# One gather in 56 replaced by 128 one-row DMAs from SyncE, and the last two tiles of each window summed as two F32R parts

## The chip, the cores and the metric

One core of a Trainium2 chip runs one program. The metric is the device time of the whole program in microseconds. The kernel before takes 4029.43 us in the median of three runs (4026.69 to 4031.82).

## The reference

Two GIN layers over a graph of 12,500 nodes and 200,000 edges sorted by destination, then a residual and a layer norm:

```python
def _gin_agg(h, src, dst, eps, n_nodes):
    agg = jax.ops.segment_sum(h[src], dst, num_segments=n_nodes)
    return (1.0 + eps) * h + agg
...
h = _gin_agg(x, src, dst, eps1, n)
h = jax.nn.relu(h @ W1a + b1a)
h = jax.nn.relu(h @ W1b + b1b)
h = _gin_agg(h, src, dst, eps2, n)
h = jax.nn.relu(h @ W2a + b2a)
out = h @ W2b + b2b
...
x = _layernorm(x + _L0_gnn_ref(x, edge_index, ...), axis=-1)
```

All numbers are float32. A row of the first layer's table has 256 values (1 KB), one of the second layer's has 512 (2 KB).

## The kernel before, in words

Edges are cut into tiles of 128 and windows of 14 tiles. Four windows are a round of 56 tiles. Each layer has 28 rounds (`ROUNDS`), so 112 windows and 1568 gathers; the program's `layer` loop runs twice, and within a layer the first round is written out and a loop runs the other 27.

GpSimd (`gather_window`, L369 to L383) issues one indirect DMA for each tile: 128 rows of the table, picked by `src_idx`, to one slot of the ring `rows`, which holds two windows. Before each of a window's four groups of tiles (`GROUPS`, L50) it waits until TensorE has summed the same group two windows earlier. TensorE (`sum_window`, L462) waits for each tile's landing and multiplies a one-hot matrix by the tile, which adds the rows to their destination nodes in PSUM (L475). A fifteenth product per window (L469) takes in the last tile of the window before, since a node may lie across the cut. In layer 1 (the first) TensorE runs, per half round, a transpose, one window, two dense products (L499), one window and the last product (L522). In layer 2 it runs one window, a transpose, one window and the last product. VectorE builds the one-hot matrices (L699), adds the node's own row (`window_z`, L747) and in layer 2 the layer norm (`result_half`, L752 to L777). ScalarE copies transposes and applies the relus.

SyncE (SP) issues everything else, in one fixed order per round (`round_steps`, L338 to L352): the indices of windows 0 and 1 of the round (`round_loads`: each waits until TensorE has summed the same window a round ago), the stores of the second half of two rounds ago, the indices of windows 2 and 3, four loads of own rows (`own_load`), the stores of the first half of the last round, and in layer 2 four loads for the residual. Each own load, residual load and store first reads its node number from SBUF to a register with `value_load` (L258, L292), with a bounds check, and waits in order.

"Layer 1" and "layer 2" stand here for the code's `layer == 0` and `layer == 1`.

Of the kernel before, what the change touches and what calls it, by code (L numbers as in the profile page):

```python
# [31 lines left out]
I32 = mybir.dt.int32  # L32
ALU = mybir.AluOpType
# [5 lines left out]
P = 128  # L39
# [10 lines left out]
GROUPS = [[(0, 4), (4, 8), (8, 11), (11, TILES)], [(0, 3), (3, 6), (6, 10), (10, TILES)]]  # L50
NG = len(GROUPS[0])
RING = 2 * TILES
EARLY = 2
# [19 lines left out]
def build(nc, x, src, dst, src_tiles, dst_tiles, w1a, b1a, w1b, b1b, w2a, b2a, w2b, b2b, eps1, eps2, out):  # L73
    ctx = ExitStack()
    with ctx:
# [16 lines left out]
        onehot = sb("onehot", [P, 2, 1 + TILES, P])  # L92
# [82 lines left out]
        rows_landed = [sem(f"rows_landed{t}") for t in range(RING)]  # L175
        onehot_built = sem("onehot_built")
        groups_summed = sem("groups_summed")
        shared_used = sem("shared_used")
        rel_ready = sem("rel_ready")
        z_done = sem("z_done")  # L180
# [11 lines left out]
        stored = sem("stored")  # L192
# [20 lines left out]
        CREDIT = 2 * NG  # L213
        def groups_after(w):
            return w * NG + NG + CREDIT
# [12 lines left out]

        block_ctx = ctx.enter_context(nc.Block())

        @block_ctx.sync
        def _(sp):
# [7 lines left out]

            for j in range(EARLY):
                load_src(j, j)
# [11 lines left out]

            def load_nodes(tile, F, tab, v, windows, layer, loaded):
# [25 lines left out]
            def store_windows(q, windows, layer):  # L281

                done, to = (b_read, hidden) if layer == 0 else (staged_done, out)
                for j in windows:
                    sp.wait_ge(done, q * WINS + j + 1 - layer * N_WIN)
                    sp.nop(nofuse=True)
                    if not (layer == 0 and first_store[0]):
                        sp.wait_ge(stored, (q * WINS + j) * 16)
                    first_store[0] = False  # L290
                    sp.nop(nofuse=True)
                    node = sp.value_load(base_i[0:1, bass.ds(q * WINS + j - layer * N_WIN, 1)],  # L292
                                         min_val=0, max_val=N_NODES)
                    sp.dma_start(to[bass.ds(node, P), :], staged[:, j, 0:F_RES[layer]]).then_inc(stored, 16)

            first_store = [True]
            for layer in range(2):
                F = F_TAB[layer]
                r0 = layer * ROUNDS
                round_loads(r0, layer, True, (0, 1))  # L300
                if layer:
                    store_windows(ROUNDS - 2, (2, 3), 0)
                round_loads(r0, layer, True, (2, 3))
                if layer:
                    store_windows(ROUNDS - 1, range(WINS), 0)
                    sp.wait_ge(stored, 16 * N_WIN)
                    sp.wait_ge(z_done, r0 * WINS)
                    sp.nop(nofuse=True)
# [45 lines left out]
                round_steps(r0 + 1, True)  # L354
                with sp.Fori(r0 + 2, r0 + ROUNDS) as r:
                    round_steps(r, False)
# [3 lines left out]
            store_windows(2 * ROUNDS - 2, (2, 3), 1)  # L360

            sp.wait_ge(z_done, 2 * N_WIN - 1)
            load_nodes(resid, F_OUT, x, 2 * N_WIN - WINS, (2, 3), 1, resid_loaded)
            store_windows(2 * ROUNDS - 1, range(WINS), 1)
            sp.wait_ge(stored, 16 * 2 * N_WIN)

        @block_ctx.gpsimd
        def _(pool):
            def gather_window(layer, w, j, r):  # L369

                pool.wait_ge(src_loaded[j], 16 * r + 16)
                for g, (t0, t1) in enumerate(GROUPS[layer]):

                    pool.wait_ge(groups_summed, w * NG + g + 1)  # L374
                    if g == NG - 1:
                        pool.nop(nofuse=True)  # L376
                        pool.wait_ge(shared_used, w + 1 - layer)
# [19 lines left out]
            for layer in range(2):  # L397
                F = F_TAB[layer]
                if layer:
                    pool.wait_ge(stored, 16 * N_WIN)  # L400
# [25 lines left out]
                with pool.Fori(first + 1, first + ROUNDS) as r:  # L426
                    for j in range(WINS):
                        gather_window(layer, r * WINS + j, j, r)

        @block_ctx.tensor  # L430
        def _(pe):
            pe.sem_inc(groups_summed, CREDIT)
            pe.sem_inc(shared_used, 2)
# [15 lines left out]
            for layer in range(2):  # L449
# [12 lines left out]
                def sum_window(w, j, r, bank_waits=True, shared=True):  # L462
# [4 lines left out]
                    if shared:  # L467
                        slot = ((j + 1) % 2) * TILES + TILES - 1
                        nc.tensor.matmul(into, onehot[:, j % 2, 0, :], rows[:, slot, 0:F],  # L469
                                         start=True, stop=False).then_inc(shared_used, 1)  # L470
                    for t0, t1 in GROUPS[layer]:
                        for t in range(t0, t1):
                            slot = (j % 2) * TILES + t
                            pe.wait_ge(rows_landed[slot], 16 * (2 * r + j // 2 + 1))
                            mm = nc.tensor.matmul(into, onehot[:, j % 2, 1 + t, :], rows[:, slot, 0:F],  # L475
                                                  start=(t == 0 and not shared), stop=(t == TILES - 1))
                        mm.then_inc(groups_summed, 1)
# [49 lines left out]
                for j in range(WINS):  # L527
# [8 lines left out]
                    sum_window(r0 * WINS + j, j, r0, bank_waits=(layer == 1 or j >= 2), shared=(j > 0))  # L536
# [20 lines left out]
        def _(act):  # L557
# [11 lines left out]
            for layer in range(2):  # L569
                r0 = layer * ROUNDS  # L570

                def copy_transposes(h):
# [17 lines left out]
                def copy_products(h, j0, reused=True):  # L590
                    if reused:
                        act.wait_ge(stored, 16 * (h * HALF - HALF))
                    for j in range(HALF):
                        act.wait_ge(b_ready, h * HALF + j + 1)
# [13 lines left out]
                first_h = layer * 2 * ROUNDS  # L608
                if layer == 0:
                    copy_transposes(first_h)  # L610
                    act.wait_ge(weights_in, 16 * 8)
                    relu_products(first_h)
                    copy_products(first_h, 0, reused=False)
                else:
                    copy_transposes(first_h)
                    normalize(first_h, 0)
                with act.Fori(r0 + 1, r0 + ROUNDS) as r:
                    for h, j0 in ((2 * r - 1, 2), (2 * r, 0)):
                        j = 2 - j0
                        if layer == 0:  # L620
                            copy_transposes(h)
                            relu_products(h)
                            copy_products(h, j0)
                        else:
                            copy_transposes(h)
# [3 lines left out]
                if layer == 0:  # L629
                    relu_products(h)  # L630
                    copy_products(h, 2)
# [4 lines left out]
        def _(dve):  # L636
# [67 lines left out]
            for layer in range(2):  # L704
# [47 lines left out]
                def result_half(h, j0, resid_at):  # L752

                    dve.wait_ge(stored, 16 * (h * HALF - HALF))
                    for j in range(HALF):
                        v = h * HALF + j
# [21 lines left out]

                def sums(r, j, reused=True):

                    w = r * WINS + j
                    if reused or j:
# [8 lines left out]
                if layer:  # L791
                    result_half(2 * r0, 0, resid_batches(r0))
                with dve.Fori(r0 + 1, r0 + ROUNDS) as r:
                    sums(r, 0)
                    sums(r, 1)
                    if layer:
                        result_half(2 * r - 1, 2, resid_batches(r))
                    sums(r, 2)
                    sums(r, 3)
                    if layer:  # L800
                        result_half(2 * r, 0, resid_batches(r))
                if layer:
                    result_half(2 * (r0 + ROUNDS) - 1, 2, 16 * N_WIN)
# [31 lines left out]
```

## Time and profile before

| | |
|---|---|
| median of three runs | 4029.43 us |
| the profiled execution, and its span | 4036.0 us, 4034.2 us |
| granted TensorE clock, mean | 0.991 |
| busy: TensorE matmul | 3739.7 us (93%) |
| busy: GpSimd | 3000.1 us (74%) |
| busy: VectorE, ScalarE | 1032.5 us (26%), 476.0 us (12%) |

The page's busy time of GpSimd leaves out the gap between two gathers. SyncE has no line there, as DMA-issuing and register instructions are not counted as busy; its issues are seen in the timeline and in the views of single lines.

### The profile page before, as it was taken

Reading aid. Unit: us, or ns where it says so; the run is one execution under the profiler, and the core shown is the slowest. Engines: PE = TensorE matmul, PEld = TensorE weight load, DVE = VectorE, ACT = ScalarE, POOL = GpSimd, SP = SyncE. Lnnn points to the kernel's source line nnn. Section 1 sums busy time; section 2 is a strip of 40 time slices with the busy share of each in tenths; the row PEclk is TensorE's granted clock in tenths of the full one; section 3 lists DMA queues with packets and bytes.
Section 4 is the critical chain, followed back from the end, with each engine's and each line's share of the span. In section 5 each row is a group of like instructions: output and inputs, shape, how many; then the busy total and the mean of one; then the engine's idle time right before and its main releaser. Section 6 shows DMA issues by size and latency. Waiting matters only on the chain.

```text
span 4034.2 us, 45896 instructions
## 1 busy us (share of the span) xinstructions
PE 3739.7 (93%) x12100; PEld 2161.5 (54%) x12100; DVE 1032.5 (26%) x4357; ACT 476.0 (12%) x1010; POOL 3000.1 (74%) x3145
## 2 busy tenths in 40 slices
PE   5999999999999999999989999999999999999998
PEld 4666666666666666666634444444444444444443
DVE  3221222222122222212113223332322333232232
ACT  0111111111111111111100000000000000000001
POOL 6777777777777777777567777777777777777775
PEclk9999999999999999999999999999999999999999
DMA  5444444444444444444377787877778787877876
GB/s 155 123 124 130 126 130 126 130 123 124 130 126 132 126 130 123 124 130 126 99 217 236 234 246 232 247 233 241 237 236 243 233 248 232 242 237 235 243 233 176
DMA packets 350353, 727.96 MB, mean 180 GB/s; under 512 B 125970, under 2 KB 169602, under 8 KB 350332
## 3 DMA queue, kind: packets, MB, share of 16 engines
q0 software_dynamic: 200704, 616.76, 52.5%
q1 hardware_dynamic: 145898, 107.82, 8.6%
q10 hardware_dynamic: 3730, 3.15, 0.2%
q8 instruction: 7, 0.11, 0.0%
q14 instruction: 14, 0.11, 0.0%
HBM read 683.43 MB, written 44.04 MB: 180 GB/s over the span
## 4 chain that ended last, share of the span: by engine, by line
POOL 57%; issue 18%; PE 18%; DMA 4%; POOLq 1%; ACT 1%; DVE 0%; SPq 0%; ACTq 0%; DVEq 0%
POOL rows L381 57%; PE a_ps L499 9%; PE sum_ps L475 7%; DMA rows<-in_x,src_idx 3%; PE b_ps L522 1%; POOLq L374 1%; DMA rows<-hidden,src_idx 1%; PE sum_ps L469 0%; ACT aT L587 0%; DMA before_cut<-in_dst 0%; POOLq L378 0%; DMA dst_idx<-in_dst_tiles 0%; SPq L250 0%; PE b_ps L520 0%; POOLq L376 0%
## 5 line engine op out<-in xcount | busy, mean ns | idle before, releaser
L475 PE MATMUL sum_ps<-rows,onehot 128*128 128x256 f32 (+1 forms) x6272 | 2252.9, 500 | 198.6 <-DMA rows<-in_x,src_idx 117.8
L381 POOL DMA_INDIRECT rows<-hidden,src_idx x1568 | 1498.1, 955 | 514.8 <-issue 473.1
L381 POOL DMA_INDIRECT rows<-in_x,src_idx x1568 | 1500.7, 957 | 486.8 <-issue 449.4
L475 PEld LDWEIGHTS sum_ps<-rows,onehot 128*128 128x128 f32 x6272 | 1131.0, 190 | 1281.3 <-DMA rows<-hidden,src_idx 495.4
L747 DVE SCALAR_TENSOR_TENSOR z<-own,own_scale,sum_ps 128x256 f32<-128x256 f32 (+1 forms) x224 | 137.4, 614 | 2706.8 <-PE sum_ps L475 2518.1
L699 DVE TENSOR_SCALAR onehot<-iota,dst_rel 128x128 f32<-128x128 f32 x3375 | 697.5, 298 | 8.0
L499 PE MATMUL a_ps<-aT,w1b_s 128*128 128x256 f32 x1792 | 401.7, 382 | 31.6 <-ACT aT L587 31.6
L522 PE MATMUL b_ps<-w2a_s,hT 128*128 128x512 f32 x896 | 393.8, 592 | 0.6 <-ACT hT L587 0.6
L499 PEld LDWEIGHTS a_ps<-aT,w1b_s 128*128 128x128 f32 x1792 | 335.9, 190 | 97.5 <-ACT aT L587 54.1
L522 PEld LDWEIGHTS b_ps<-w2a_s,hT 128*128 128x128 f32 x896 | 170.2, 190 | 191.3 <-issue 187.5
L522 PE MATMUL b_ps<-w2b_s,hT 128*128 128x256 f32 x896 | 225.0, 394 | 0.0
L499 PE MATMUL a_ps<-zT,w1a_s 128*128 128x256 f32 x896 | 217.9, 399 | 0.7 <-ACT zT L577 0.7
L499 PEld LDWEIGHTS a_ps<-zT,w1a_s 128*128 128x128 f32 x896 | 176.9, 203 | 34.9 <-ACT zT L577 1.0
L522 PEld LDWEIGHTS b_ps<-w2b_s,hT 128*128 128x128 f32 x896 | 162.1, 191 | 55.2 <-issue 37.5
L587 ACT ACTIVATE aT<-a_ps,b1a_s 128x256 f32<-128x256 f32 x224 | 106.3, 474 | 644.5 <-PE a_ps L499 644.5
L469 PE MATMUL sum_ps<-rows,onehot 128*128 128x256 f32 (+1 forms) x444 | 180.0, 487 | 0.0
L580 ACT ACTIVATE hT<-t_ps,b2a_s 128x256 f32<-128x256 f32 x224 | 94.2, 471 | 618.5 <-PE t_ps L488 618.5
L600 ACT ACTIVATE std<-var_eps 128x2 f32<-128x2 f32 x56 | 11.4, 203 | 1196.0 <-DVE var_eps L770 1196.0
L595 ACT ACTIVATE staged<-b_ps 128x512 f32<-128x512 f32 x112 | 66.9, 597 | 685.2 <-PE b_ps L522 685.2
L587 ACT ACTIVATE hT<-a_ps,b1b_s 128x256 f32<-128x256 f32 x224 | 106.2, 474 | 327.1 <-PE a_ps L499 327.1
L488 PEld LDWEIGHTS t_ps<-ident,z 128*128 128x128 f32 x672 | 78.6, 141 | 103.8 <-issue 58.0
L488 PE MATMUL t_ps<-ident,z 128*128 128x128 f32 x672 | 112.6, 283 | 22.8 <-ACT hT L580 22.2
(58 smaller groups left out, 498.4 us busy)
## 6 DMA issues: line engine op xcount, KB each, us to landing
hidden<-staged SPq DMA_DIRECT2D x112, 256.0 KB, 2.6
own<-hidden SPq DMA_DIRECT2D x112, 256.0 KB
rows<-in_x,src_idx POOLq DMA_INDIRECT x1568, 2.8
rows<-hidden,src_idx POOLq DMA_INDIRECT x1568, 3.8
own<-in_x SPq DMA_DIRECT2D x112, 128.0 KB
resid<-in_x SPq DMA_DIRECT2D x112, 128.0 KB, 3.6
out<-staged SPq DMA_DIRECT2D x112, 128.0 KB, 3.4
dst_idx<-in_dst_tiles SPq DMA_DIRECT2D x225, 7.5 KB
```

What stands on the lines that cost most here:

```text
L374: pool.wait_ge(groups_summed, w * NG + g + 1)
L381: pool.indirect_dma_start(out=rows[:, slot, 0:F_TAB[layer]], out_offset=None, in_=table[layer][0:N_NODES, :], in_offset=bass.IndirectOffse ...
L469: nc.tensor.matmul(into, onehot[:, j % 2, 0, :], rows[:, slot, 0:F], start=True, stop=False).then_inc(shared_used, 1)
L475: mm = nc.tensor.matmul(into, onehot[:, j % 2, 1 + t, :], rows[:, slot, 0:F], start=(t == 0 and not shared), stop=(t == TILES - 1))
L488: mm = nc.tensor.transpose(into[:, j * P:(j + 1) * P], z[:, j0 + j, k * P:(k + 1) * P], ident[:, :])
L499: mm = nc.tensor.matmul(a_ps[:, m % 2, 0:NODES_H], w[:, k, m * P:(m + 1) * P], inT[:, k, :], start=(k == 0), stop=(k == blocks - 1))
L522: mm = nc.tensor.matmul(into, hT[:, k, j * P:(j + 1) * P], w_last[layer][:, k, :], start=(k == 0 and layer == 0), stop=(k == MB - 1))
L580: nc.scalar.activation(hT[:, k, :], t_ps[:, k % 2, 0:NODES_H], ACT.Relu, bias=b2a_s[:, k:k + 1]).then_inc(t_read, 1)
L587: nc.scalar.activation(to[:, m, :], a_ps[:, m % 2, 0:NODES_H], ACT.Relu, bias=bias[:, m:m + 1]).then_inc(a_read, 1)
L595: nc.scalar.activation(staged[:, j0 + j, :], b_ps[:, j, :], ACT.Copy).then_inc(b_read, 1)
L699: nc.vector.tensor_scalar(onehot[:, slot, t, :], iota[:, :], dst_rel[:, slot, t:t + 1], None, ALU.is_equal).then_inc(onehot_built, 1)
L747: nc.vector.scalar_tensor_tensor(out=z[:, j, 0:F], in0=own[:, j, 0:F], scalar=own_scale[:, layer:layer + 1], in1=sum_ps[:, j % 2, 0:F], op ...
```

## The change

- `GROUPS` puts the last two tiles of a window (12 and 13) first in GpSimd's order and last in TensorE's. They are split: ScalarE copies each piece to `high` (F32R) and once more to PSUM (`split_high`), VectorE subtracts that from the rows to give `low` (`split_low`), and TensorE multiplies the one-hot matrix, now F32R, by `high` and by `low`. The product with the tile of the window before is split as well. So three float32 products of 15 per window become six F32R products.
- In all rounds but the first of each layer, tile 11 of window 3 is no longer gathered by GpSimd. SP issues 128 DMAs of one row each to `fetched`, in four parts of 32 (`fetch_chunk`). Ahead of each part 32 addresses are loaded to registers from `fetch_at`, which VectorE computes at the start of its round from indices that SP loads (`load_fetch_idx`). TensorE waits for eight semaphores before that tile's product.
- SP's order is new: indices of windows 2 and 3, the wait for `fetch_at_ready`, part 0, own loads, store 0, part 1, store 1, in layer 2 the residual loads, the next round's fetch indices and the indices of its windows 0 and 1, part 2, store 2, part 3, store 3.
- SP's node numbers are loaded several at a time without the run-time bounds check, and `stored` becomes one semaphore per window of a round.

```diff
-GROUPS = [[(0, 4), (4, 8), (8, 11), (11, TILES)], [(0, 3), (3, 6), (6, 10), (10, TILES)]]
+SPLIT_0 = TILES - 2
+GROUPS = [[(SPLIT_0, TILES), (0, 4), (4, 8), (8, SPLIT_0)]] * 2
+SPLIT = [1, 1]
+PIECE = 512
...
+FETCH_J, FETCH_T = WINS - 1, TILES - 3
+ROWS_SEM = 16
+SP_CHUNKS = (32, 32, 32, 32)
...
-        onehot = sb("onehot", [P, 2, 1 + TILES, P])
+        onehot = sb("onehot", [P, 2, 1 + TILES, P], F32R)
+        fetched = sb("fetched", [P, F_HID])
+        fetch_idx = sb("fetch_idx", [1, P], I32)
+        fetch_at = sb("fetch_at", [1, P], I32)
+        high = sb("high", [P, 2, SPLIT_T * F_HID], F32R)
+        low = sb("low", [P, 2, SPLIT_T * F_HID], F32R)
...
+        def fetch_rows(eng, kind, p0, n, layer):
+
+            row = F_TAB[layer] * 4
+            flat = table[layer].bitcast(U8).rearrange("n f -> (n f)")
+            starts = load_regs(kind, fetch_at[0:1, p0:p0 + n], (N_NODES - 1) * row,
+                               "each row's DMA checks its own address in the table")
+            for p, at in enumerate(starts, start=p0):
+                eng.dma_start(fetched[p:p + 1, 0:F_TAB[layer]].bitcast(U8),
+                              flat[bass.ds(at, row)].rearrange("(o b) -> o b", o=1)
+                              ).then_inc(fetch_landed[p // ROWS_SEM], 16)
...
-                for j in windows:
-                    node = sp.value_load(base_i[0:1, bass.ds(v + j - layer * N_WIN, 1)],
-                                         min_val=0, max_val=N_NODES)
+                for j, node in zip(windows, node_regs(v + windows[0] - layer * N_WIN, len(windows))):
                     sp.dma_start(tile[:, j % WINS, 0:F], tab[bass.ds(node, P), :]).then_inc(loaded, 16)
...
-                def round_steps(r, first):
-                    round_loads(r, layer, False, (0, 1))
-                    if not first:
-                        store_windows(r - 2, (2, 3), layer)
+                def round_steps(r, last=False):
                     round_loads(r, layer, False, (2, 3))
+                    sp.wait_ge(fetch_at_ready, r - layer)
+                    sp.nop(nofuse=True)
+                    fetch_chunk(0)
                     sp.wait_ge(z_done, r * WINS)
                     sp.nop(nofuse=True)
                     own_load(r, layer)
-                    store_windows(r - 1, (0, 1), layer)
+                    store_windows(r - 1, (0,), layer)
+                    fetch_chunk(1)
+                    store_windows(r - 1, (1,), layer)
                     if layer:
...
+                    if not last:
+                        load_fetch_idx(r + 1, layer)
+                        round_loads(r + 1, layer, False, (0, 1))
+                    fetch_chunk(2)
+                    store_windows(r - 1, (2,), layer)
+                    fetch_chunk(3)
+                    store_windows(r - 1, (3,), layer)
...
+                        if fetched_tile and j == FETCH_J and t == FETCH_T:
+                            continue
                         pool.indirect_dma_start(out=rows[:, slot, 0:F_TAB[layer]], out_offset=None, in_=table[layer][0:N_NODES, :],
...
+                            if fetched_tile and j == FETCH_J and t == FETCH_T:
+                                for landed in fetch_landed:
+                                    pe.wait_ge(landed, 16 * ROWS_SEM * (r - layer))
+                                mm = nc.tensor.matmul(into, onehot[:, j % 2, 1 + t, :].bitcast(F32), fetched[:, 0:F],
+                                                      start=False, stop=False)
+                                continue
...
+                    for g in range(n_split):
+                        pe.wait_ge(low_done, pieces_before(w, layer) + pieces_to(layer, g) + LOW_CREDIT)
+                        for t in range(*groups[g]):
+                            for n, tile in enumerate((high, low)):
+                                last = n == 1 and g == n_split - 1 and t == groups[g][1] - 1
+                                mm = nc.tensor.matmul(into, onehot[:, j % 2, 1 + t, :],
+                                                      part(tile, layer, j, t, t + 1), start=False, stop=last)
...
                 with dve.Fori(r0 + 1, r0 + ROUNDS) as r:
+                    dve.wait_ge(fetch_idx_in, 16 * (r - layer))
+                    nc.vector.tensor_scalar(fetch_at[:, :], fetch_idx[:, :], float(F * 4), None, ALU.mult
+                                            ).then_inc(fetch_at_ready, 1)
                     sums(r, 0)
```

## Rows read from the trace of the kernel before

**Rows 1.** Head of the page: span, then busy us, share and instructions by engine.
```profile
span 4034.2 us, 45896 instructions
...
PE 3739.7 (93%) x12100; PEld 2161.5 (54%) x12100; DVE 1032.5 (26%) x4357; ACT 476.0 (12%) x1010; POOL 3000.1 (74%) x3145
```

**Rows 2.** Page part 5: line, engine, operation xcount | busy us, mean ns | idle before, releaser.
```profile
L381 POOL DMA_INDIRECT rows<-hidden,src_idx x1568 | 1498.1, 955 | 514.8 <-issue 473.1
...
L595 ACT ACTIVATE staged<-b_ps 128x512 f32<-128x512 f32 x112 | 66.9, 597 | 685.2 <-PE b_ps L522 685.2
```

**Rows 3.** Waits of GpSimd, whole run: total us, times, longest us.
```profile
POOL rows L381 <- issue: 922.5, 3026, 0.3
POOL rows L381 <- PE sum_ps L475: 39.2, 106, 7.2
```

**Rows 4.** One round of layer 2: busy us and count by engine, clock, DMA share, GB/s.
```profile
3001.30:3071.70 70.40, 67.81 (x178) 29.82 (x176) 21.50 (x87) 5.95 (x14) 53.33 (x57) 1.00 0.80 239
```

**Rows 5.** Timeline of SyncE, start of a round of layer 1: start us, us, line.
```profile
792.33 0.33 SPq L235 DMA_DIRECT2D src_idx<-in_src_tiles  x1
792.75 0.39 SPq L239 DMA_DIRECT2D dst_idx<-in_dst_tiles  x1
794.24 3.79 SPq L260 DMA_DIRECT2D own<-in_x  x4
```

**Rows 6.** Timeline of SyncE, a round of layer 2.
```profile
3001.30 0.35 SPq L235 DMA_DIRECT2D src_idx<-in_src_tiles  x1
...
3018.38 0.33 SPq L235 DMA_DIRECT2D src_idx<-in_src_tiles  x1
...
3071.71 0.35 SPq L235 DMA_DIRECT2D src_idx<-in_src_tiles  x1
```

**Rows 7.** Views of lines L258 and L260: ns min/median/max, first and last start.
```profile
L258 SPq FUSED_REGOPS  x648: 37/152/159, 38.0 to 3992.1; - x162
L258 SPq TENSOR_LOAD <-base_i x336: 262/268/323, 37.7 to 3991.8; - x168
...
L260 SPq DMA_DIRECT2D own<-in_x x112: 332/336/373, 38.8 to 1928.7; - x112
L260 SPq MOVE own<-hidden x112: 29/29/29, 2026.8 to 3941.7; - x112
```

**Rows 8.** Views of lines L245 and L567: a 125-row load, and a one-row load (ScalarE).
```profile
L245 SPq DMA_DIRECT2D z<-in_dst x1: 288/288/288, 2.1 to 2.1; - x1
...
L567 ACTq DMA_DIRECT2D b2b_s<-in_L_gnn_b2b x1: 3437/3437/3437, 41.8 to 41.8; - x1
```

**Rows 9.** Timeline of layer 2 from the end of window 3: all engines.
```profile
3018.09 0.69 PE L520 MATMUL b_ps<-b2b_s,ones 1*128 1x256 f32 x2
...
3023.95 12.18 PE L475 MATMUL sum_ps<-rows,onehot 128*128 128x512 f32 x28
...
3025.14 0.16 DVE L775 SCALAR_TENSOR_TENSOR shift<-meanvar,rstd 128x2 f32<-128x2 f32 x1
...
3035.97 0.60 PE L488 MATMUL t_ps<-ident,z 128*128 128x128 f32 x4
...
3037.56 1.03 PE L469 MATMUL sum_ps<-rows,onehot 128*128 128x512 f32 x2
```

**Rows 10.** Timeline of TensorE in layer 1: a window's sum without waits.
```profile
891.85 6.21 PE L475 MATMUL sum_ps<-rows,onehot 128*128 128x256 f32 x28
897.89 7.03 PE L522 MATMUL b_ps<-w2a_s,hT 128*128 128x512 f32 x16
```

**Rows 11.** DMA view, 1000 us of layer 2; last line: the same of layer 1.
```profile
q0 software_dynamic: 63492, 208.12, 70.3%
q1 hardware_dynamic: 40797, 30.39, 9.7%
...
resid<-in_x SPq DMA_DIRECT2D x56, 128.0 KB, 3.7
...
src_idx<-in_src_tiles SPq DMA_DIRECT2D x57, 7.0 KB, 1.8
```

More of the change, by code:

```diff
@@ L32 @@
 I32 = mybir.dt.int32
+U8 = mybir.dt.uint8
 ALU = mybir.AluOpType
@@ L175, in build @@
         rows_landed = [sem(f"rows_landed{t}") for t in range(RING)]
+        fetch_idx_in = sem("fetch_idx_in")
+        fetch_at_ready = sem("fetch_at_ready")
+        fetch_landed = [sem(f"fetch_landed{k}") for k in range(P // ROWS_SEM)]
         onehot_built = sem("onehot_built")
@@ L191, in build @@
         shift_ready = sem("shift_ready")
-        stored = sem("stored")
+        stored = [sem(f"stored{j}") for j in range(WINS)]
         dve_step = sem("dve_step")
@@ L213, in build, with pieces_before, pieces_to, high_bank @@
         CREDIT = 2 * NG
+        LOW_CREDIT = 2 * max(PER_WIN)
+        def pieces_before(w, layer):
+            return w * PER_WIN[layer] + layer * N_WIN * (PER_WIN[0] - PER_WIN[1])
+        def pieces_to(layer, g):
+            return sum(PIECES[layer][:g + 1])
+        def high_bank(layer, n):
+            return t_ps[:, 1, :] if layer == 0 else a_ps[:, n % 2, :]
+        HIGH_BANKS = [1, 2]
+        def piece_tiles(layer):
+            for g in range(SPLIT[layer]):
+                t0, t1 = GROUPS[layer][g]
+                for t in range(t0, t1, PIECE_T[layer]):
+                    yield t, t + PIECE_T[layer]
+        def part(tile, layer, j, t0, t1):
+            F = F_TAB[layer]
+            return tile[:, j % 2, (t0 - SPLIT_0) * F:(t1 - SPLIT_0) * F]
         def groups_after(w):
@@ L227, in load_flag, with gathers_to, stores, load_regs @@
             return eng.value_load(general_i[0:1, 0:1], min_val=0, max_val=1)
+        def gathers_to(j, t, r, layer, first_round):
+            if (j % 2) * TILES + t != FETCH_SLOT:
+                return 2 * r + j // 2 + 1
+            return r + 1 + layer + (0 if first_round and j < FETCH_J else 1)
+        STORE_CREDIT = 16
+        def stores(r):
+            return 16 * r + STORE_CREDIT
+        def load_regs(kind, ap, most, reason):
+            return nc.values_load_multi_w_load_instructions(
+                ap, [kind], min_val=0, max_val=most, skip_runtime_bounds_check_because=reason)[1]
+        def fetch_rows(eng, kind, p0, n, layer):
[7 more added lines that the diff above has]
+                              ).then_inc(fetch_landed[p // ROWS_SEM], 16)
         block_ctx = ctx.enter_context(nc.Block())
@@ L239, in load_dst @@
                 sp.dma_start(dst_idx[:, j, :], dst_tiles[:, bass.ds(w * TILES, 1 + TILES)]).then_inc(dst_loaded[j], 16)
+            for j in range(WINS):
+                sp.sem_inc(stored[j], STORE_CREDIT)
             for j in range(EARLY):
@@ L299, in _ @@
                 r0 = layer * ROUNDS
[L300 to L303, printed above, removed]
+                round_loads(r0, layer, True)
                 if layer:
                     store_windows(ROUNDS - 1, range(WINS), 0)
-                    sp.wait_ge(stored, 16 * N_WIN)
+                    for j in range(WINS):
+                        sp.wait_ge(stored[j], stores(ROUNDS))
                     sp.wait_ge(z_done, r0 * WINS)
@@ L399, in _ @@
                 if layer:
-                    pool.wait_ge(stored, 16 * N_WIN)
+                    for j in range(WINS):
+                        pool.wait_ge(stored[j], stores(ROUNDS))
                 with pool.If(general):
@@ L467, in sum_window @@
                     if shared:
[L468 to L471, printed above, removed]
+                        for n, tile in enumerate((high, low)):
+                            mm = nc.tensor.matmul(into, onehot[:, j % 2, 0, :], part(tile, layer, j + 1, TILES - 1, TILES),
+                                                  start=(n == 0), stop=False)
@@ L472, in sum_window @@
+                        mm.then_inc(shared_used, 1)
+                    n_split = SPLIT[layer]
+                    groups = GROUPS[layer]
+                    for t0, t1 in groups[n_split:]:
                         for t in range(t0, t1):
                             slot = (j % 2) * TILES + t
-                            pe.wait_ge(rows_landed[slot], 16 * (2 * r + j // 2 + 1))
-                            mm = nc.tensor.matmul(into, onehot[:, j % 2, 1 + t, :], rows[:, slot, 0:F],
-                                                  start=(t == 0 and not shared), stop=(t == TILES - 1))
+                            if fetched_tile and j == FETCH_J and t == FETCH_T:
[4 more added lines that the diff above has]
+                                continue
+                            pe.wait_ge(rows_landed[slot], 16 * gathers_to(j, t, r, layer, not fetched_tile))
+                            mm = nc.tensor.matmul(into, onehot[:, j % 2, 1 + t, :].bitcast(F32), rows[:, slot, 0:F],
+                                                  start=(t == groups[n_split][0] and not shared), stop=False)
+                        mm.then_inc(groups_summed, 1)
@@ L570, in _, with split_high @@
                 r0 = layer * ROUNDS
+                def split_high(w, j, r):
+                    act.wait_ge(groups_summed, groups_after(w) - 2 * NG)
+                    act.wait_ge(shared_used, w + 1 - layer)
+                    slot = (j % 2) * TILES
+                    form = "p (t f) -> p t f"
+                    for n, (t0, t1) in enumerate(piece_tiles(layer)):
+                        for t in range(t0, t1):
+                            act.wait_ge(rows_landed[slot + t], 16 * (2 * r + j // 2 + 1))
+                        here = rows[:, slot + t0:slot + t1, 0:F_TAB[layer]]
+                        nc.scalar.activation(part(high, layer, j, t0, t1).rearrange(form, t=t1 - t0), here, ACT.Copy
+                                             ).then_inc(high_done, 1)
+                        act.wait_ge(low_done, pieces_before(w, layer) + n + 1 - HIGH_BANKS[layer] + LOW_CREDIT)
+                        nc.scalar.activation(high_bank(layer, n).bitcast(F32R).rearrange(form, t=t1 - t0), here, ACT.Copy
+                                             ).then_inc(high_done, 1)
                 def copy_transposes(h):
@@ L777, in result_half, with split_low @@
                     dve.wait_ge(shift_ready, n + 1)
+                def split_low(w, j):
+                    slot = (j % 2) * TILES
+                    form = "p (t f) -> p t f"
+                    for n, (t0, t1) in enumerate(piece_tiles(layer)):
+                        dve.wait_ge(high_done, (pieces_before(w, layer) + n + 1) * 2)
+                        nc.vector.tensor_tensor(
+                            part(low, layer, j, t0, t1).rearrange(form, t=t1 - t0),
+                            rows[:, slot + t0:slot + t1, 0:F],
+                            high_bank(layer, n).rearrange(form, t=t1 - t0),
+                            ALU.subtract).then_inc(low_done, 1)
                 def sums(r, j, reused=True):
                     w = r * WINS + j
+                    split_low(w, j)
                     if reused or j:
```

96 lines of the change are left out of this document (62 added, 34 removed).

## The prediction, made before the changed kernel ran

> **What bounds the kernel now.** I read the page's head first [rows 1]. TensorE stands at 93% and GpSimd at 74%, and one would take TensorE for the bound. The costliest groups [rows 2] and GpSimd's waits [rows 3] say otherwise. A gather is 0.955 us, and nearly every one of the 3136 starts some 0.30 us after the last for no other reason than "issue" (922.5 us in 3026 times); on TensorE it waits 39.2 us in the whole run. The wait and the work make one gather in 1.257 us. A round has 56 gathers, 56 x 1.257 = 70.4 us, and that is what lies between the same SP issue in two rounds (3071.71 - 3001.30 = 70.41 us) [rows 6]. So GpSimd's rate of gathers sets both layers: 56 rounds x 70.4 = 3942 us of 4034.2. TensorE is only close behind. In layer 2 the last product and a window run without a wait from 3018.09 to 3035.97, 17.9 us; the next transpose takes 1.6 us (to 3037.56), and the second window, 15 products at 12.18 / 14 = 0.87 us, another 13.0: 32.5 us of the half round's 35.2 [rows 9]; of the 70.40 us round it counts 67.81 as busy [rows 4] since a starved matmul is still counted.
>
> **GpSimd's part of the change.** 27 rounds in each layer lose one gather: 54 x 1.257 = 68 us at most, if nothing else comes to set the round. A round would be 55 x 1.257 = 69.1 us. That is the whole gain on offer: 1.7%.
>
> **The split tiles.** Each window gets two copies of ScalarE and one subtraction of VectorE in layer 1, four and two in layer 2, each over 512 columns. A 512-column copy of ScalarE takes 0.597 us [rows 2], so 2.4 us of ScalarE in a window of 17.6 us, on an engine at 12%; VectorE, at 26%, takes about as much for half as many. TensorE needs the result only at the window's end, 11 us after it starts, and that hides it. If that cover is gone the window ends up to 2.4 us late, which GpSimd's lead of most of a window (it gathers to a ring of two) takes up. No row shows an F32R product. A float32 one is two records and takes 6.21 / 14 = 0.44 us in layer 1 [rows 10], 12.18 / 14 = 0.87 us in layer 2 [rows 9]. If F32R takes a quarter, three products of a window save half (0.65 and 1.3 us per window); if it takes the full price, they cost 1.3 and 2.6 us more. I take the quarter. It moves TensorE, not the bound, so it enters the sum with 0, and with -2 us for the shorter tails after the last gather of the two layers.
>
> **SP's part, which decides.** SP now has a cycle. Part 0 may not start before TensorE has read the last round's `fetched` (the indices of window 3 wait for its sum), and TensorE can't sum tile 11 of window 3 before all 128 rows are in. Everything that SP issues between lies in this cycle, in order.
>
> One row's DMA, c: an issue is 0.332 to 0.336 us here [rows 7], and from one to the next with a register move between (792.33 to 792.75) 0.42 us, so 0.09 us beside the issue itself [rows 5]. The shortest issue of a large load is 0.288 us, of 125 rows [rows 8]. That brackets c between 0.378 and 0.423; a single row has less to describe, so I take 0.40: 128 x 0.40 = 51.2 us. The only one-row load of the trace stood 3.4 us in its issue [rows 8], behind bias loads of 4-byte elements on its queue; it is a far upper bound, and shows that such an issue can back up.
>
> One part's registers, L: a load of one value takes 0.268 us, a register move 0.029 us [rows 7]. No row shows 32 at once. The lower end is 0.27 us (one trip for all), the upper 32 x 0.268 = 8.6 us. I take one trip and a move for each further register, 0.268 + 31 x 0.029 = 1.17 us, 4.7 us for four parts, as the nearest rows for a register write are moves.
>
> The rest of the cycle in layer 1: indices of window 3, 1.05 us (792.33 to 793.14, and 0.24 for the wait and register work ahead [rows 5]); own loads, 3.79 us before, without three single loads and four checks (0.15 us each [rows 7]) some 2.6; stores 0, 1 and 2 with their waits and a load each, 1.0 apiece, 3.0; fetch indices 0.45; two pairs of index loads 1.9; then landing of the last rows 2.0 (1.8 us in layer 1 for small loads [rows 11]), TensorE's tile 11 and four F32R products 0.9, and semaphores 0.4. Sum 12.3. With 51.2 and 4.7 it is 68.2 us, just below 69.1: GpSimd stays the bound, and 27 x 1.26 = 34 us are gained.
>
> In layer 2 three terms are larger. The addresses come from VectorE after `result_half`, which needs the last product: from the end of window 3 (3018.09) to `shift` (3025.14 + 0.16) are 7.2 us [rows 9], with the multiplication 7.6 instead of 1.05. The residual loads add 2.4. Landing takes 3.7 us [rows 11] less the 0.3 of its issue, and TensorE's part 1.7. Sum 23.4, with 51.2 and 4.7 it is 79.3 us. That is 8.9 us over the 70.4 of before, 27 x 8.9 = 240 us. GpSimd then waits for slots, through TensorE, in every round.
>
> Sum: 4034.2 - 34 + 240 - 2 = 4238 us of span; the execution lies 1.8 us over its span, 4240, and the median of the runs 6.6 us below the profiled one: 4233 us.
>
> Code length: the loop grows by some 400 instructions of SP. 
>
> **Rivals.**
> 1. SP keeps up in both layers (the other side). It needs 128c + 4L under 48.0 us, so that layer 2's cycle is under 71.4: c = 0.366 at L = 0.27, or 0.338 at 1.17. The 0.288 us issue speaks for it (0.288 + 0.09 = 0.378 is nearly there), as does the single descriptor; every loop issue at 0.33 speaks against it. Fully met it gives 4029.4 - 68 - 2 = 3960 us.
> 2. A register costs as much in a group as alone. L = 8.6: layer 1 has 12.3 + 51.2 + 34.3 = 97.8, layer 2 108.9 us; 27 x (27.4 + 38.5) = 1780, so 5810 us. With half the single price for each further one, L = 0.27 + 31 x 0.134 = 4.4, it is 27 x (10.8 + 21.7) = 878 and 4905 us; with a quarter, L = 2.3, it is 4450. For it: the only load row is dear, nine moves' worth. Against: nothing in the rows shows that the trip is paid per register. The Trainium skill (Runtime: NRT & Kernel Launch, Instruction fetch mechanics) gives about 200 ns per register even in bulk; by that L would be 6.4, the cycles 89 and 100 us, and the time, as an estimate from that page, 5340 us. No row here shows it.
> 3. The rows go to one DMA engine and load it. Layer 2 moves 208.12 MB in 70.3% of 16 engines' 1000 us [rows 11], which is 0.11 us for a 2 KB row; 128 rows would be 14 us in 70, on top of the 80% that the engines show: it would be full, and gathers land late or the issue backs up as in [rows 8]. At 5% of layer 2 it is +95 us if nothing else binds: 4120, and with a queue that backs up far more. [...]
> 4. F32R at the full price: layer 2's half round 32.5 + 2 x 2.6 = 37.7 us of TensorE, 75.4 per round, 4029 - 34 + 27 x 5.0 = 4130 us.
>
> **How the numbers follow.** Forecast, SP sets layer 2's round and perhaps slightly layer 1's, 4045 to 4450 us: 0.40. Rival 1: 0.25, of which nearly all is under 4021. A near tie (4021 to 4037) where its two halves meet: 0.05. Rival 2: 0.22, of which 0.09 lies below 4905. Rivals 3 and 4: 0.08. Two changes of 0.2% (8 us) are about what a measurement of this kernel can tell apart, so faster 0.25, same 0.05, slower 0.70. The forecast's own range is 4045 to 4450. Both bounds of the unknown load can't be in a range of eight in ten; it goes from 3955 to 4905, up to half the single price per register, and leaves out some 0.15 above and 0.03 below.
>
> **What would show it.** In SP's timeline of the changed kernel: the start-to-start time of two row DMAs (0.40), the length of a 32-register load (1.2), and how long SP waits before the indices of window 3. If SP waits there, GpSimd still sets the round (69.1); if it doesn't, SP does. GpSimd's gap should stay at 0.30 us in layer 1, and show waits on TensorE in layer 2 of some 10 us per round; TensorE's wait for `fetched` shows as a wait on a DMA ahead of tile 11 of window 3. An F32R product in layer 2 should take near 0.2 us. The prediction is wrong first in c (0.01 us is 1.3 us per round, 35 us in layer 2) and L (1 us is 4 us per round and 108 us per layer that SP sets).

## The result, and the profile after

The changed kernel takes 4244.68 us in the median (four runs, 4228.83 to 4265.18) against 4029.4 of before: 1.0537 times as long, with a 95% interval of 1.0491 to 1.0584. The profiled execution took 4240.81 us, its span 4239.1. The forecast was 4233 us.

The head and parts 2 and 5 of the page after (engine, busy us, share, instructions; then slices; then the costliest groups) answer to [rows 1] and [rows 2]:

```profile
span 4239.1 us, 61054 instructions
...
PE 3677.2 (87%) x12100; PEld 2275.6 (54%) x12100; DVE 1252.6 (30%) x4747; ACT 818.8 (19%) x1682; POOL 2936.0 (69%) x3091
...
POOL 6777777777777777774776666666666666666663
PEclk9999999999999999998988898888889898998888
...
SPq 33%; POOL 25%; PE 18%; issue 17%; DMA 5%; DVE 2%; ACT 0%; POOLq 0%; ACTq 0%; DVEq 0%
...
L476 POOL DMA_INDIRECT rows<-hidden,src_idx x1541 | 1465.1, 951 | 774.3 <-issue 470.9
L476 POOL DMA_INDIRECT rows<-in_x,src_idx x1541 | 1469.5, 954 | 481.2 <-issue 450.2
```

The second half of the run is where it differs. GpSimd stays at "7" through layer 1 and falls to "6" in layer 2, TensorE's granted clock falls with it, and SP's queue now leads the chain that ended last (33%). Before, it had no weight there:

```profile
POOL 57%; issue 18%; PE 18%; DMA 4%; POOLq 1%; ACT 1%; DVE 0%; SPq 0%; ACTq 0%; DVEq 0%
```

The gathers of layer 1 have the idle time of before (481.2 us against 486.8); those of layer 2 have 774.3 against 514.8.

The busy time of 1000 us in each layer after (columns: us, then PE, PEld, DVE, ACT, POOL busy with counts, clock, DMA share, GB/s), to be read beside [rows 4]:

```profile
500.00:1500.00 1000.00, 927.00 (x3704) 673.59 (x3703) 259.12 (x1059) 215.94 (x433) 757.77 (x795) 0.97 0.45 130
2500.00:3500.00 1000.00, 838.10 (x2198) 437.14 (x2196) 333.26 (x1201) 176.93 (x375) 653.29 (x688) 0.88 0.70 210
```

795 gathers against 688. In layer 1, 1000 us / 795 is 1.258 us a gather, the rate of before, and 55 of them make a round of 69.2 us. In layer 2, 1000 / 688 x 55 is 79.9 us. So 27 x (70.4 - 69.2) = 32 us were gained and 27 x (79.9 - 70.4) = 256 us lost, which with the 4034.2 us of before is 4258; the measured span is 19 us less, which I don't assign (the stretch between the layers, the ends and the first rounds are what is left).

Where layer 2's rounds went, in the waits of GpSimd, of TensorE and of SP's queue in the same stretch:

```profile
POOL rows L476 <- issue: 191.1, 626, 0.4
POOL rows L476 <- DVE low L927: 150.0, 33, 7.4
...
PE sum_ps L577 <- DMA fetched<-hidden: 87.8, 12, 8.0
...
SPq L425 <- DVE fetch_at L950: 91.8, 12, 9.7
SPq L351 <- PE sum_ps L589: 0.2, 1, 0.2
```

GpSimd waits 150 us for slots; before, 1.8 us in such a stretch was all that it waited for TensorE. TensorE waits some 7.3 us a round for the fetched rows. And SP has one wait per round, for the addresses, 7.7 us; it has none left for the indices of windows 2 and 3, so it is late everywhere else. In layer 1 SP still waits for TensorE ahead of those indices, some 5 us a round, so there GpSimd sets the round. The line of GpSimd before (layer 2), and that of SP after (layer 1):

```profile
POOL rows L381 <- PE sum_ps L475: 1.8, 6, 0.3
```

```profile
SPq L351 <- PE sum_ps L589: 71.6, 17, 6.8
```

The end of one such cycle in the timeline of all engines (start us, us, engine, line):

```profile
3099.83 4.49 SPq L302 DMA_DIRECT2D fetched<-hidden  x13
3105.39 0.38 SPq L370 DMA_DIRECT2D out<-staged  x1
3106.84 2.05 PE L577 MATMUL sum_ps<-fetched,onehot 128*128 128x512 f32 x2 [7.69 <-DMA fetched<-hidden]
3107.90 1.42 PE L589 MATMUL sum_ps<-high,onehot 128*128 128x512 f32 x1
...
3111.38 0.38 SPq L316 DMA_DIRECT2D dst_idx<-in_dst_tiles  x1
3111.67 3.78 PE L636 MATMUL b_ps<-w2b_s,hT 128*128 128x256 f32 x8
...
3116.25 2.00 PE L636 MATMUL b_ps<-w2b_s,hT 128*128 128x256 f32 x8
```

The last row is issued at 3104.3. TensorE has it 2.5 us later, needs 3.7 us for tile 11 and the split products, then 7.4 us until the last product is through and the next window starts (3110.52 to 3117.89; 5.0 us before the change), after which VectorE makes the layer norm and the addresses; part 0 of the next round starts with its register load at 3121. This cycle, from part 0 to part 0, is 82.1 us long, 2 us over the mean. Tile 11 and the first product of eight records (3.78 us) run at the lower clock (granted 0.50, that is 1.2 GHz), the second of eight (2.00 us) at the full one (1.00, 2.4 GHz). TensorE had been idle for 7.69 us ahead of tile 11. The granted clock of the two stretches (third number from the end), and the same eight records before the change, 1.99 us:

```profile
3106.90:3115.30 8.40, 8.40 (x16) 4.77 (x16) 0.75 (x1) 0.00 (x0) 6.36 (x7) 0.50 0.78 231
3116.30:3120.00 3.70, 3.70 (x15) 2.70 (x15) 1.53 (x7) 0.20 (x1) 2.79 (x4) 1.00 0.70 208
```

```profile
3018.71 1.99 PE L522 MATMUL b_ps<-w2b_s,hT 128*128 128x256 f32 x8
```

### The profile page after: what moved, and what is told of

Same layout as the page of the kernel before. It is cut to its first block, busy times and chain, and to the rows that moved or that the text cites. A ratio compares the mean times of both kernels' runs of the same rounds, so it can differ in the third digit from the quotient of the medians.

```text
span 4239.1 us, 61054 instructions
## 1 busy us (share of the span) xinstructions
PE 3677.2 (87%) x12100; PEld 2275.6 (54%) x12100; DVE 1252.6 (30%) x4747; ACT 818.8 (19%) x1682; POOL 2936.0 (69%) x3091
## 3 DMA queue, kind: packets, MB, share of 16 engines
q1 hardware_dynamic: 159830, 118.49, 9.3%
## 4 chain that ended last, share of the span: by engine, by line
SPq 33%; POOL 25%; PE 18%; issue 17%; DMA 5%; DVE 2%; ACT 0%; POOLq 0%; ACTq 0%; DVEq 0%
POOL rows L476 25%; SPq L302 21%; SPq L292 7%; PE b_ps L636 5%; PE a_ps L613 5%; PE sum_ps L581 4%; SPq L341 2%; DMA rows<-in_x,src_idx 2%; DMA fetched<-hidden 2%; PE sum_ps L589 2%; PE sum_ps L577 1%; PE b_ps L634 1%; SPq L370 1%; SPq L312 1%; SPq L316 0%
## 5 line engine op out<-in xcount | busy, mean ns | idle before, releaser
L476 POOL DMA_INDIRECT rows<-hidden,src_idx x1541 | 1465.1, 951 | 774.3 <-issue 470.9
L581 PE MATMUL sum_ps<-rows,onehot 128*128 128x256 f32 (+1 forms) x5268 | 1849.7, 499 | 147.2 <-DMA rows<-in_x,src_idx 110.1
L476 POOL DMA_INDIRECT rows<-in_x,src_idx x1541 | 1469.5, 954 | 481.2 <-issue 450.2
L581 PEld LDWEIGHTS sum_ps<-rows,onehot 128*128 128x128 f32 x5268 | 981.5, 193 | 916.1 <-issue 569.5
L841 DVE TENSOR_SCALAR onehot<-iota,dst_rel 128x128 fp32r<-128x128 f32 x3375 | 691.9, 297 | 8.0
L927 DVE TENSOR_TENSOR low<-rows,t_ps 128x512 fp32r<-128x512 f32 x112 | 77.0, 687 | 1047.5 <-ACT t_ps L699 1047.5
L589 PE MATMUL sum_ps<-high,onehot 128*128 128x256 f32 (+1 forms) x448 | 237.1, 538 | 127.8 <-DVE low L927 127.7
L636 PE MATMUL b_ps<-w2b_s,hT 128*128 128x256 f32 x896 | 308.9, 505 | 0.0
L577 PE MATMUL sum_ps<-fetched,onehot 128*128 128x256 f32 (+1 forms) x108 | 70.7, 747 | 186.9 <-DMA fetched<-hidden 186.9
L696 ACT ACTIVATE high<-rows 128x512 fp32r<-128x512 f32 x336 | 208.2, 620 | 38.1 <-DMA rows<-hidden,src_idx 38.1
L589 PEld LDWEIGHTS sum_ps<-high,onehot 128*128 128x128 f32 x448 | 101.8, 227 | 202.4 <-DVE low L927 170.0
L927 DVE TENSOR_TENSOR low<-rows,a_ps 128x512 fp32r<-128x512 f32 x224 | 151.3, 686 | 192.9 <-ACT a_ps L699 192.7
```

What stands on the lines that cost most here:

```text
L577: mm = nc.tensor.matmul(into, onehot[:, j % 2, 1 + t, :].bitcast(F32), fetched[:, 0:F], start=False, stop=False)
L581: mm = nc.tensor.matmul(into, onehot[:, j % 2, 1 + t, :].bitcast(F32), rows[:, slot, 0:F], start=(t == groups[n_split][0] and not shared), ...
L589: mm = nc.tensor.matmul(into, onehot[:, j % 2, 1 + t, :], part(tile, layer, j, t, t + 1), start=False, stop=last)
L636: mm = nc.tensor.matmul(into, hT[:, k, j * P:(j + 1) * P], w_last[layer][:, k, :], start=(k == 0 and layer == 0), stop=(k == MB - 1))
L696: nc.scalar.activation(part(high, layer, j, t0, t1).rearrange(form, t=t1 - t0), here, ACT.Copy).then_inc(high_done, 1)
L841: nc.vector.tensor_scalar(onehot[:, slot, t, :], iota[:, :], dst_rel[:, slot, t:t + 1], None, ALU.is_equal).then_inc(onehot_built, 1)
```

## The experiments

Each is compared with the kernel before on the same chip. Its median was 4024.89 us for the split alone, the fetched tile in layer 1 alone, the addresses earlier and TensorE kept busy, and 4022.04 us for the other three. The changed kernel was not run on these chips again; its 4244.68 us stand against 4029.4, so a difference between two versions of different groups is uncertain by some 3 to 7 us.

**The split alone.** The fetched tile is taken out; SP's new order stays.

```diff
-                        if fetched_tile and j == FETCH_J and t == FETCH_T:
-                            continue
...
-                    fetch_chunk(0)
```

> The split of the last two tiles alone, with the changed kernel's order of SyncE but without the fetched tile (GpSimd gathers all 56 tiles again). Theory A (SyncE's cycle around the fetched tile makes layer 2 longer): without the fetch GpSimd sets both layers at 70.4 us a round, 4010 to 4035 us in all. Theory B (the split's copies on ScalarE and VectorE, for whose result TensorE waits 138 us in 1000 us of layer 2, make it longer): layer 2 stays near 79 us a round, 4150 us or more.

Measured: 4023.47 us, 0.9997 (0.9987 to 1.0006). The split and the reordered queue cost nothing and gain nothing, as Theory A has it. TensorE gets quicker (920.92 us busy in 1000 us of layer 2, 962.62 before) and GpSimd still sets the round, with 795 gathers:

```profile
2500.00:3500.00 1000.00, 920.92 (x2496) 416.72 (x2494) 379.33 (x1335) 201.48 (x428) 757.99 (x795) 1.00 0.79 238
```

Its F32R products of one window in TensorE's timeline, at the full clock (start us, us):

```profile
3012.41 0.79 PE L571 MATMUL sum_ps<-high,onehot 128*128 128x512 f32 x1
3013.04 0.39 PE L571 MATMUL sum_ps<-low,onehot 128*128 128x512 f32 x1
3013.27 0.40 PE L571 MATMUL sum_ps<-high,onehot 128*128 128x512 f32 x1
3013.50 0.40 PE L571 MATMUL sum_ps<-low,onehot 128*128 128x512 f32 x1
```

The 138 us of Theory B added two waits that overlap, 60.4 us of the products and 77.6 us of their weight loads; in the changed kernel TensorE itself waited 60.4 us for `low`.

**The fetched tile alone.** No split, the groups of before.

```diff
-GROUPS = [[(SPLIT_0, TILES), (0, 4), (4, 8), (8, SPLIT_0)]] * 2
+GROUPS = [[(0, 4), (4, 8), (8, 11), (11, TILES)], [(0, 3), (3, 6), (6, 10), (10, TILES)]]
...
-                    split_low(w, j)
```

> The fetched tile alone, without the split: float32 products throughout, the old groups, tile 11 now ahead of tiles 12 and 13. SyncE's order is that of the changed kernel. Theory A: SyncE's cycle sets layer 2 with or without the split; TensorE's part behind the rows is 3 float32 products (2.6 us) instead of one and four F32R (1.7 to 1.9), so about 1 us more a round, 4225 to 4290 us. Theory B (the split's work or its waits make the round long): 4150 us or less.

Measured: 4246.48 us, 1.0551 (1.0535 to 1.0567). The whole loss is there without the split. In layer 2 TensorE waits 119.7 us in 1000 for the fetched rows, the clock of that stretch is 0.92, and GpSimd starts 687 gathers in it (688 in the changed kernel):

```profile
PE sum_ps L573 <- DMA fetched<-hidden: 119.7, 13, 11.1
```

```profile
2500.00:3500.00 1000.00, 844.89 (x2169) 401.22 (x2167) 268.82 (x1086) 72.90 (x175) 652.78 (x687) 0.92 0.70 211
```

The extra 1 us that I gave the three float32 products isn't seen; what I wrote is thus met in the total, not shown in that term.

**The fetched tile in layer 1 alone.** The skips of GpSimd and TensorE, SP's row DMAs and loads of indices, and VectorE's addresses are all made conditional on the layer.

```diff
-                        if fetched_tile and j == FETCH_J and t == FETCH_T:
+                        if layer == 0 and fetched_tile and j == FETCH_J and t == FETCH_T:
```

> The fetched tile in layer 1 alone; layer 2 gathers all 56 tiles and SyncE issues no row there; the split stays in both. Theory A: layer 1 keeps its gain of some 32 us, layer 2 is back at 70.4 us a round, 3990 to 4005 us. Theory B: 4150 us or more.

Measured: 3995.43 us, 0.9921 (0.9905 to 0.9938). Layer 1 keeps its gain, layer 2 is back: 29 us off 4024.9, for the 34 of the forecast's sum. This version is faster than the kernel before and than the changed one.

**The addresses earlier.** VectorE multiplies the next round's indices right after its last window sum, ahead of the layer norm.

```diff
                     sums(r, 3)
+                    addresses(r + 1)
                     if layer:
                         result_half(2 * r, 0, r, resid_batches(r))
```

> One thing moved: VectorE computes the next round's addresses right after its last window sum, ahead of the layer norm of that half, so SyncE needn't wait for the last product and the norm. Theory A: the wait of 7.6 to 10.5 us leaves SyncE's cycle in layer 2, which falls from 79.9 to about 70 us; GpSimd (69.1 us) and SyncE are then level; 3965 to 4010 us in all. Theory B, or a theory by which the row DMAs or their landing are the limit: no more than 1% below the changed kernel, 4200 to 4245 us.

Measured: 4029.27 us, 1.0007 (0.9997 to 1.0016), so 215 us of the change's loss are gone with one multiplication moved (SP's loads and the semaphore counts are fitted to it). It is not the 3965 to 4010 that I expected. The waits of SP's queue in the 1000 us stretch of layer 2, and the timeline of the end of one round:

```profile
SPq L351 <- PE sum_ps L592: 2.0, 4, 1.1
```

```profile
2999.92 0.33 SPq L312 DMA_DIRECT2D src_idx<-in_src_tiles  x1
...
3054.12 10.70 SPq L302 DMA_DIRECT2D fetched<-hidden  x32
3065.84 0.39 SPq L370 DMA_DIRECT2D out<-staged  x1
3070.15 0.35 SPq L312 DMA_DIRECT2D src_idx<-in_src_tiles  x1
3070.60 0.38 SPq L316 DMA_DIRECT2D dst_idx<-in_dst_tiles  x1
3071.65 0.33 SPq L312 DMA_DIRECT2D src_idx<-in_src_tiles  x1
```

SP waits for next to nothing any more. Its own order takes 71.7 us (2999.92 to 3071.65), and that is now the round, 2.6 us over GpSimd's 69.1. Two items in it were larger than I had counted: the jump at the end of the loop (3066.23 to 3070.15, 3.9 us between two issues, with no wait worth the name; in layer 1 the same gap is 0.75 us), which in the changed kernel had been hidden behind landing and TensorE, and the register loads.

**Four issues off SP.** On top of the last one, ScalarE issues the residual loads of layer 2.

```diff
-                        load_nodes(resid, F_OUT, x, (r - 1) * WINS, range(2, 2 + WINS), layer, resid_loaded)
...
+                            if j == 0:
+                                nodes = load_regs(mybir.EngineType.Activation,
...
+                                    act.dma_start(resid[:, k % WINS, 0:F_OUT], x[bass.ds(node, P), :]
+                                                  ).then_inc(resid_loaded, 16)
```

> As addr_early, and in layer 2 ScalarE issues the four residual loads of a round instead of SyncE (they took 2.4 us of SyncE's order with their register load). In addr_early SyncE issued without a pause in layer 2 (it waited 2.0 us in 1000) and its round was 71.9 us. Theory A (SyncE's own issue time is the round): 71.9 - 2.4 = 69.5 us in layer 2, 4029 - 65 = 3964 us, 3955 to 3980. If another limit (landing, GpSimd behind VectorE, ScalarE's four issues in the way of the split copies) holds the round: 4000 us or more.

Measured: 3957.47 us, 0.9840 (0.9827 to 0.9853). This is the fastest version, and 64.6 us under its pair, of the 68 that GpSimd's part allows. GpSimd's waits in layer 2, and the same 1000 us of it:

```profile
POOL rows L474 <- issue: 232.6, 763, 0.3
POOL rows L474 <- PE sum_ps L579: 6.1, 20, 0.3
```

```profile
2500.00:3500.00 1000.00, 920.74 (x2552) 434.64 (x2552) 388.45 (x1380) 204.66 (x435) 757.48 (x796) 0.99 0.81 244
```

796 gathers in 1000 us, the full rate, while SP fetches its tile, and the clock is at 0.99.

**Eight loads of 16 registers instead of four of 32**, where SP's own time is the round.

```diff
-SP_CHUNKS = (32, 32, 32, 32)
+SP_CHUNKS = (16,) * 8
```

> As addr_early, with the registers loaded in eight parts of 16 instead of four of 32. If a load costs one trip plus some 58 ns for each further register (0.27 alone, 2.06 to 2.15 for 32), 16 take 1.15 us and the eight 9.2 instead of 8.4: layer 2's round 0.8 to 1.2 us longer, 4050 to 4062 us. If a load's cost is one fixed trip of 2 us whatever its count, eight cost 16.8: the round 8.4 us longer in layer 2 and SyncE would set layer 1 too, 4250 us or more.

Measured: 4072.35 us, 1.0125 (1.0109 to 1.0140), 43 us over the version with four parts. The register loads in layer 2, here and in the changed kernel (ns, least, median, most):

```profile
L292 SPq TENSOR_LOAD <-fetch_at x108: 972/1236/1432, 2505.0 to 3486.8; - x108
```

```profile
L292 SPq TENSOR_LOAD <-base_i x303: 282/469/1277, 36.7 to 4214.9; - x152
L292 SPq TENSOR_LOAD <-fetch_at x216: 1871/2068/2752, 91.2 to 4199.1; - x108
...
L302 SPq DMA_DIRECT2D fetched<-hidden x3456: 227/228/341, 2076.6 to 4211.3; - x192
```

16 registers take 1.24 us, 32 take 2.07: 0.052 us for each further register and 0.40 us for the load. Eight loads of 16 are 8 x 1.24 - 4 x 2.07 = 1.6 us a round more, and 27 x 1.6 = 43 us. The gathers of 1000 us of layer 2 agree: 748 of them make a round of 73.5 us, against 71.9 with four parts (765). It came out above my 4050 to 4062; 1.15 us for a load, where it is 1.24, is 0.7 us a round of that. A fixed trip whatever the count is excluded, and so is the full price for each.

**TensorE kept busy in its wait.** Eight products by zeros are added to the sum of layer 2 ahead of the wait for the rows; they leave it as it is.

```diff
+                                for _ in range(8 if layer else 0):
+                                    nc.tensor.matmul(into, zeros[:, :], w1b_s[:, 0, 0:F], start=False, stop=False)
```

> The changed kernel with eight products by a matrix of zeros added into the same sum in layer 2, just ahead of the wait for the fetched rows (7.7 us long in one round), so that TensorE is not idle there. Theory C (a part of the longer cycle is TensorE's clock, which falls to 1.2 GHz in that wait and doubles tile 11, the split products and the last product behind it): granted clock in layer 2 back from 0.88 to above 0.95, the round 3 to 5 us shorter, 4100 to 4165 us. If the clock costs nothing that counts: 4230 to 4260 us.

Measured: 4172.02 us, 1.0360 (1.0343 to 1.0377), 73 us less than the changed kernel, 2.7 us a round, just outside my 4100 to 4165. The zeros, then tile 11, in its timeline, and its 1000 us of layer 2:

```profile
3180.15 3.78 PE L640 MATMUL b_ps<-w2b_s,hT 128*128 128x256 f32 x8
...
3212.63 7.03 PE L578 MATMUL sum_ps<-w1b_s,zeros 128*128 128x512 f32 x16
3220.11 1.10 PE L581 MATMUL sum_ps<-fetched,onehot 128*128 128x512 f32 x2 [0.44 <-DMA fetched<-hidden]
...
3222.06 0.69 PE L638 MATMUL b_ps<-b2b_s,ones 1*128 1x256 f32 x2
3222.68 2.00 PE L640 MATMUL b_ps<-w2b_s,hT 128*128 128x256 f32 x8
...
3226.88 0.59 PE L568 MATMUL sum_ps<-high,onehot 128*128 128x512 f32 x1
```

```profile
2500.00:3500.00 1000.00, 915.13 (x2489) 468.49 (x2488) 340.56 (x1228) 183.78 (x389) 677.95 (x713) 0.95 0.72 219
```

After the zeros tile 11 takes 1.10 us and not 2.05, and the product of eight 2.00 and not 3.78. From tile 11 to the last product are 2.0 us and not 3.7, from there to the next window 4.8 and not 7.4. More work on TensorE made the kernel faster. Another such stretch (3.78 us at 3180) stays half a round earlier, behind a wait of 3.3 us for `low`.

## Why the prediction came out as it did

The total was right to 12 us, and what sets each layer is as forecast: GpSimd in layer 1, SP's cycle around `fetched` in layer 2. That layer 2's cycle came within 0.6 us is luck. Three of its parts were wrong and cancelled: the row DMAs were 10 us too dear, the register loads 3.6 us too cheap, and the rest of the cycle some 7 us too short.

- GpSimd's part. 1.257 us a gather and 69.1 us a round was what I took; layer 1 shows 1.258 and 69.2. The gain on offer, 68 us, was reached within 4 us by the version with four issues off SP. Right.
- The split at 0. Shown by the version with the split alone. In the timelines at the full clock one F32R product of 512 columns starts 0.23 us after another, so a tile, with two of them, costs 0.46 for 0.87: the quarter price for each product. The first of a group costs more. In the version with the split alone the next one starts 0.63 us after it, or 0.42 in the pair from the window before, so the six of a window take 2.1 us for the 2.6 of float32, half a microsecond saved and not 1.3. Rival 4, with 5.2 us for the six, is out.
- One row's DMA, c. I took 0.40 between 0.378 and 0.423. It is an issue of 0.228 us [rows 7 have 0.332 for 128 rows] with 0.09 of move and gap beside it, 0.32; 32 of them take 10.3 us. A single row is a third cheaper to issue than 128 rows, and the bracket was drawn from large loads alone. The term is 41.2 us instead of 51.2.
- One part's registers, L. I took 1.17 us for a trip and cheap moves; it is 2.07. The four are 8.3 us instead of 4.7. A further register costs 0.052 us, about a fifth of a lone load, and nearer to two moves than to one. Of rival 2 the full price (L = 8.6) and the half (4.4) are out. Its mildest form, a quarter of the single price (2.3), is nearly what the load costs; that the time isn't its 4450 us is due to the cheaper row DMAs. The Trainium skill (Runtime: NRT & Kernel Launch, Instruction fetch mechanics) has some 200 ns per register even in bulk; the trace, with 52 ns for a load from SBUF, doesn't agree.
- Layer 1's cycle. With 49.5 for the two terms my sum is 61.8 us, under 69.2; by SP's wait of 5 us a round it is about 64. Right, with more room than I gave it.
- Layer 2's cycle. My 79.3 against 79.9. With the measured rows and loads my other items would have given 23.4 + 49.5 = 72.9; 7 us are thus missing from the rest. In the cycle shown above, 82.1 us long, the wait for the addresses is 10.5 us from the end of window 3 (I had 7.6), TensorE's part behind the rows 3.7 us (I had 1.7), and the residual loads, own loads and stores about 1 us each over mine; the landing, 2.5 us, is 1.3 under mine with its semaphores. The first two are mainly the lower clock behind TensorE's wait, which I had left out altogether: I wrote that TensorE would wait for the rows and did not ask what that wait does to the clock. Behind the zeros the same two stretches are 1.7 and 2.6 us shorter; over all rounds the zeros gave back 2.7 us a round.
- The branch. I left it out of the sum as a microsecond or two. SP's gap at the loop's end is 3.9 to 4.5 us in the changed kernel's layer 2, against 0.75 in layer 1. It costs nothing in the changed kernel, as SP then waits for TensorE and the addresses in any case. It counts once the wait for the addresses is gone. The gap goes with packets of the instruction queue: the 1000 us of layer 2 have 62 of them (line below), those of layer 1 none, and one falls into the gap shown (3105.8 to 3109.8). The Trainium skill's rule on a taken branch to code that is not held (same page and section) is borne out in kind: part 3 of the profile's page counts 148 packets of the instruction queue after the change against 14 before.

```profile
q14 instruction: 62, 0.51, 0.2%
```

- Rival 1 asked for 128c + 4L under 48.0 us. By my own sum that only makes layer 2's loss (71.4 for 70.4 us) smaller than layer 1's gain; to keep up with GpSimd's 69.1 it would have to be under 45.7. It is 49.5, over both, and the rest of the cycle is 7 us longer than either bound assumed. With the address wait and the residual loads taken out of the cycle, SP does keep up.
- Rival 3. The rows' engines didn't hold anything: gathers land in 4.2 us in the fastest version, against 3.8, and GpSimd waits 10 us in 1000. SP's queue has 159,830 packets after the change and 145,898 before, two more for each of the 6912 rows and of the 54 loads of fetch indices, so a row isn't spread over 16 engines. Whether all rows go to the same one, no run shows.

Two things stay open. How the excess of layer 2's cycle divides between the lower clock and the queueing of SP's single issues (one own load stood 1.04 us in its issue) is not separated beyond the 2.7 us. And why the loop of layer 2 has these packets in every round, five of them, while that of layer 1, nearly as long, has none in 1000 us, wasn't tried; that it is the place of the code relative to what is held is a guess.

## What to carry to other kernels

When work is moved to an idle queue, write down the cycle that the single buffer makes: from the buffer's release through every issue in order, the landing and the reader, back to the release. What waits in that cycle for something unrelated (here addresses, one multiplication, behind a layer norm) is worth more than any of the issues: moving it gave 215 us. And when a wait of several microseconds is put on TensorE, reckon that what follows may run at half the clock: here it did behind waits of 3.3 and 7.7 us.

## What the runs showed of the hardware

A DMA of one row takes 0.228 us of SP's issue, one of 128 rows 0.332. A load of n values to registers from SBUF takes about 0.40 + 0.052 n us for 16 and 32; below that the fit is too high, as a load of one took 0.27 and one of four 0.48. SP's gap at the loop's end was 0.75 us in layer 1, where the instruction queue moved nothing in 1000 us, and 3.9 to 4.5 in layer 2, where it moved 62 packets. TensorE was idle 7.69 us and came back at 1.2 GHz, and sixteen product records of zeros in that place kept it at 2.4.
